# First stage of an audio tower: each batch written out, the sixth tile's values moved to the batch's end, three products in other PSUM banks

## The diff under test

The loops over b are unrolled on all engines. `values(b, 5)` moves from the next step to the end of its own step, behind the transposes `make` 4 and 5; its normalised residual and statistics on DVE (`finish`, `stats`, `collect`) move with it. The fifth tile's values get bank 1, and `make` 4 gets bank 0. The normalised rows xn get two buffers, and their copy xn_kept on POOL goes. On POOL, the sum hb = resid + beta of a batch now waits until x2 of the batch before is written.

```diff
-        xn = sb("xn", [TILE, TILES, D])
-        xn_kept = sb("xn_kept", [TILE, 2, TILES, D])
+        xn = sb("xn", [TILE, 2, TILES, D])
...
-        ps_out = ps[0:TILE, 5, 0:D]
+        ps_out = [ps[0:TILE, 1 if i == 4 else 5, 0:D] for i in range(TILES)]
...
         def make_bank(n):
-            return {1: ps_close, 5: ps[:, 3, :], 7: ps[:, 2, :]}.get(n, ps_make)
+            return {1: ps_close, 4: ps[:, 0, :], 5: ps[:, 3, :], 7: ps[:, 2, :]}.get(n, ps_make)
+
+        def xn_tile(b, i):
+            return xn[:, bass.ds(b % 2, 1), i, :].rearrange("p a d -> p (a d)")
...
-                wait(pe, make_read, MAKES * b + (0, 0, 1, 3, 4, 4, 6, 6)[n])
+                wait(pe, make_read, MAKES * b + (0, 0, 1, 3, 3, 3, 6, 6)[n])
...
-                if i == 0:
-                    pe.wait_ge(make_read, MAKES * (b + 1))
+                if i < 2:
+                    pe.wait_ge(make_read, MAKES * b + (MAKES - 1 if i == 0 else MAKES))
...
-                if i == TILES - 1 and not (isinstance(b, int) and b == BATCH - 1):
-                    pe.wait_ge(v_ready, b + 2)
                 pe.wait_ge(probsT_ready, n + 1)
-                wait(pe, y_ready, n)
+                if i != 4:
+                    wait(pe, y_ready, n - (i == 5))
                 for j in range(i + 1):
-                    mm = pe.matmul(ps_out, probsT[:, j, :],
+                    mm = pe.matmul(ps_out[i], probsT[:, j, :],
...
-                    if i == 0 and has_close:
-                        values(b - 1, TILES - 1)
...
-                if has_attend and has_close:
-                    pe.wait_ge(probsT_ready, TILES * (b + 1))
-                for n in (4, 5, 6, 7):
-                    if has_make:
-                        make(b + 1, n)
-                    if has_close and n < 7:
-                        close(b - 1, n - 4)
+                if has_make:
+                    make(b + 1, 4)
+                    make(b + 1, 5)
+                if has_attend:
+                    values(b, TILES - 1)
+                for n in range(3):
+                    if has_close:
+                        close(b - 1, n)
+                    if has_make and n < 2:
+                        make(b + 1, 6 + n)
...
-            with pe.Fori(2, BATCH - 1) as b:
+            for b in range(2, BATCH - 1):
                 step(b, True, True, True)
...
             def step(b, has_make, has_attend, has_close):
-                if has_close:
-                    c = b - 1
-                    wait(pool, h2_ready, TILES * c)
-                    pool.tensor_tensor(hb[:], T.resid[:, bass.ds(TILES * c, TILES), :],
-                                       bet[:, :].unsqueeze(1).to_broadcast([TILE, TILES, D]), ALU.add).then_inc(hb_ready, 1)
-                    rsqrt(ve2_done, b, rs2, ve2, rs2_done)
                 if has_make:
                     rsqrt(ve1_done, b + 2, rs1, ve1, rs1_done, nm1, shift1)
                 if has_close:
                     rsqrt(ve3_done, b, rs3, ve3, rs3_done)
-                if has_make:
-                    pool.wait_ge(xn_ready, PAIRS * (b + 2))
-                    pool.tensor_copy(xn_kept[:, bass.ds((b + 1) % 2, 1), :, :].rearrange("p a i d -> p (a i) d"), xn[:])\
-                        .then_inc(xn_kept_ready, 1)
+                if has_attend:
+                    wait(pool, x2_ready, PAIRS * b)
+                    wait(pool, h2_ready, TILES * b)
+                    pool.tensor_tensor(hb[:], T.resid[:, bass.ds(TILES * b, TILES), :],
+                                       bet[:, :].unsqueeze(1).to_broadcast([TILE, TILES, D]), ALU.add).then_inc(hb_ready, 1)
+                    rsqrt(ve2_done, b + 1, rs2, ve2, rs2_done)
...
-                    if has_close and i == 0:
-                        finish(b - 1, TILES - 1)
...
+                if has_attend:
+                    finish(b, TILES - 1)
+                    stats(lambda t: y_tile(b, t), (TILES - 1,), st2)
+                    collect(st2, mv2, ve2, ve2_done)
                 if has_make:
                     if not has_attend:
                         dve.wait_ge(weights_loaded, 16 * LOADS)
```

More of the change, by code:

```diff
@@ L232, in conv_and_causal_attention @@
         xn_ready = sem("xn_ready")
-        xn_kept_ready = sem("xn_kept_ready")
         v_done, v_ready = sem("v_done"), sem("v_ready")
@@ L251, in wait @@
         def wait(eng, semaphore, value):
-            if not isinstance(value, int) or value > 0:
+            if value > 0:
                 eng.wait_ge(semaphore, value)
         def make_bank(n):
-            return {1: ps_close, 5: ps[:, 3, :], 7: ps[:, 2, :]}.get(n, ps_make)
+            return {1: ps_close, 4: ps[:, 0, :], 5: ps[:, 3, :], 7: ps[:, 2, :]}.get(n, ps_make)
+        def xn_tile(b, i):
+            return xn[:, bass.ds(b % 2, 1), i, :].rearrange("p a d -> p (a d)")
         def x_rows(b):
@@ L286, in step @@
                 if has_make:
-                    if not (isinstance(b, int) and b == BATCH - 2):
+                    if b < BATCH - 2:
                         src = x_rows(b + 2)
@@ L293, in step @@
                     c = b - 1
-                    row, tile = sp.snap(SEQ * c), sp.snap(TILES * c)
+                    row, tile = SEQ * c, TILES * c
                     sp.wait_ge(x2_ready, PAIRS * (c + 1))
@@ L304, in _ @@
             step(1, True, True, True)
-            with sp.Fori(2, BATCH - 2) as b:
+            for b in range(2, BATCH - 2):
                 step(b, True, True, True)
@@ L335, in make @@
                     for i in (2 * g, 2 * g + 1):
-                        mm = pe.transpose(bank[:, 128 * (i % 2):128 * (i % 2) + TILE], xn[:, i, :], T.ident[0:TILE, 0:TILE])
+                        mm = pe.transpose(bank[:, 128 * (i % 2):128 * (i % 2) + TILE], xn_tile(b, i), T.ident[0:TILE, 0:TILE])
                 else:
@@ L357, in project_v @@
                 wait(pe, probsT_ready, TILES * b)
-                wait(pe, y_ready, TILES * b - 1)
+                wait(pe, y_ready, TILES * b)
                 for i in range(TILES):
@@ L388, in turn_probs @@
                     wait(pe, close_read, CLOSES * (b - 1))
-                    if not (isinstance(b, int) and b == BATCH - 1):
+                    if b < BATCH - 1:
                         pe.wait_ge(make_read, MAKES * (b + 1) + PAIRS)
@@ L462, in norm @@
                 act.wait_ge(rs_done, b + 1)
-                first = act.snap(TILES * b)
+                first = TILES * b
                 for t in range(TILES):
-                    step = act.activation(to[:, t, :], T.resid[:, bass.ds(first + t, 1), :].rearrange("p a d -> p (a d)"),
+                    step = act.activation(to(t), T.resid[:, bass.ds(first + t, 1), :].rearrange("p a d -> p (a d)"),
                                           ACT.Identity, bias=shift[:, t:t + 1], scale=rs[:, t:t + 1])
@@ L483, in step @@
                     if has_make and i == 4:
[L484 to L488, removed]
+                        wait(act, y_ready, TILES * b)
+                        norm(b + 1, lambda t: xn_tile(b + 1, t), rs1, shift1, rs1_done, xn_ready)
+                for n in (4, 5):
+                    if has_make:
                         move_pair(make_done, MAKES * (b + 1) + n + 1, xnT, make_bank(n), n - 3, make_read)
-                    if has_make and n >= 6:
+                for n in (6, 7, 8):
+                    if has_close:
+                        move_pair(close_done, CLOSES * (b - 1) + n - 5, x2T, ps_close, n - 6, close_read)
+                    if has_make and n < 8:
                         columns = slice((n - 6) * HALF, (n - 5) * HALF)
@@ L495, in step @@
                             .then_inc(make_read, 1)
-                    if has_close and n < 7:
-                        move_pair(close_done, CLOSES * (b - 1) + n - 3, x2T, ps_close, n - 4, close_read)
                 if has_make:
@@ L512, in _ @@
             step(1, True, True, True)
-            with act.Fori(2, BATCH - 1) as b:
+            for b in range(2, BATCH - 1):
                 step(b, True, True, True)
@@ L562, in _ @@
             step(1, True, True, True)
-            with pool.Fori(2, BATCH - 1) as b:
+            for b in range(2, BATCH - 1):
                 step(b, True, True, True)
@@ L621, in finish @@
                 if i == 0:
-                    dve.wait_ge(xn_kept_ready, b + 1)
+                    dve.wait_ge(xn_ready, PAIRS * (b + 1))
                 dve.wait_ge(pv_done, n + 1)
-                dve.scalar_tensor_tensor(y_tile(b, i), ps_out, row_inv[:, i:i + 1],
-                                         xn_kept[:, bass.ds(b % 2, 1), i, :].rearrange("p a d -> p (a d)"),
+                dve.scalar_tensor_tensor(y_tile(b, i), ps_out[i], row_inv[:, i:i + 1], xn_tile(b, i),
                                          ALU.mult, ALU.add).then_inc(y_ready, 1)
@@ L629, in close @@
                 if i == 0:
-                    stats(lambda t: y_tile(b, t), (TILES - 1,), st2)
-                    collect(st2, mv2, ve2, ve2_done)
```

(2 more changed lines are left out.)

## The computation

```python
h = _L0_tok_ref(x, L0_tok_weight, L0_tok_bias)        # 9 taps, 64 -> 128 channels
h = h + _L0_attn_ref(_layernorm(h, axis=-1), ...)     # causal softmax, then y = x + o, norm, gamma, beta
h = h + _L0_ffn_ref(_layernorm(h, axis=-1), ...)      # expert choice
h = h + _L1_attn_ref(_layernorm(h, axis=-1), ...)     # sigmoid attention, 8 heads
h = h + _L1_ffn_ref(_layernorm(h, axis=-1), ...)      # top-1 of 8 experts
```

## Baseline

| what | value |
|---|---|
| time, median of 3 runs | 1052.92 us (1052.36 to 1054.49) |
| the profiled execution's own time | 1050.92 us |
| its span | 1049.2 us |
| PE busy over the span | 807.4 us (77%) |
| DVE, ACT, POOL busy | 551.3, 534.5, 452.9 us |
| first stage: from the start to the last logits copy and its store | about 280 us |
| PE's granted clock at 106 to 108, 108 to 110, 110 to 112, 112 to 114 us | 1.00, 0.70, 0.50, 0.94 |
| PE busy in the same four stretches of 2 us | 0.43, 1.04, 1.88, 2.00 us |

### Its profile

The page is one execution under the profiler, slowest core; times in us unless marked ns, Lnnn a source line. Parts: engine busy times, 40 slices in busy tenths (PEclk is TensorE's granted clock), DMA queues, the critical chain, the costliest instruction groups (busy, mean ns, idle before and its releaser), DMA issues. The chain is left out here.

```text
span 1049.2 us, 29074 instructions
## 1 busy us (share of the span) xinstructions
PE 807.4 (77%) x10491; PEld 609.3 (58%) x10492; DVE 551.3 (53%) x2145; ACT 534.5 (51%) x1002; POOL 452.9 (43%) x450
## 2 busy tenths in 40 slices
PE   3989888887210689777752599999999999489996
PEld 3777666665100266554441266776777765278995
DVE  1477666676378644433112345666566553545554
ACT  1444445553000123222211499999999999256663
POOL 2121122221200478888873221844854736424443
PEclk9999999998655599989885699999999999789999
DMA  2281111101220334444332653634544452123331
GB/s 55 58 215 46 46 30 45 40 15 32 58 7 0 77 62 65 66 71 69 58 35 42 155 157 69 143 107 103 125 116 115 103 128 58 43 85 89 93 90 35
DMA packets 73164, 78.79 MB, mean 75 GB/s; under 512 B 19611, under 2 KB 61467, under 8 KB 73059
## 3 DMA queue, kind: packets, MB, share of 16 engines
q1 hardware_dynamic: 53251, 58.03, 22.2%
q0 software_dynamic: 19136, 17.96, 9.5%
q10 hardware_dynamic: 672, 1.34, 0.5%
HBM read 46.89 MB, written 30.83 MB: 74 GB/s over the span
## 5 line engine op out<-in xcount | busy, mean ns | idle before, releaser
L1438 ACT ACTIVATE d_weights<-d_ps 125x750 f32<-125x750 f32 x384 | 284.5, 794 | 33.2 <-PE d_ps L1273 23.1
L1273 PE MATMUL d_ps<-d_qs,d_ks 96*32 96x375 bf16 (+1 forms) x3072 | 196.5, 328 | 13.2 <-DMA d_qs<-split_q 12.4
L1365 PE MATMUL d_ps<-d_weights,d_v_wide 125*32 125x188 f32 (+2 forms) x2944 | 190.7, 330 | 0.0
L537 POOL TENSOR_TENSOR rs<-ve,minus_half 125x6 f32<-125x6 f32 x24 | 32.5, 1354 | 199.7 <-DVE ve L587 199.7
L1365 PEld LDWEIGHTS d_ps<-d_weights,d_v_wide 125*32 125x32 f32 x2944 | 94.5, 111 | 30.7 <-ACT d_weights L1438 0.5
L981 POOL DMA_INDIRECT residual_rows<-c_ys,c_ids_out x64 | 101.5, 1586 | 24.0 <-issue 20.7
L1273 PEld LDWEIGHTS d_ps<-d_qs,d_ks 96*32 96x32 bf16 (+1 forms) x3072 | 76.4, 96 | 58.6 <-issue 20.0
L1507 POOL DMA_INDIRECT moe_rows<-d_rows,d_place x48 | 59.0, 1229 | 115.2 <-DVE d_place L1672 78.5
L970 POOL DMA_INDIRECT c_xs<-x_rows,c_ids x64 | 63.6, 994 | 80.9 <-DVE c_ids L1078 65.9
L1056 ACT ACTIVATE c_hT<-c_ps,c_b 128x512 f32<-128x512 f32 x64 | 44.0, 687 | 96.0 <-PE c_ps L1019 95.7
L1920 POOL DMA_INDIRECT out<-e_out,e_token x54 | 52.4, 971 | 74.5 <-DVE e_out L2023 74.2
(11 more groups left out here) (277 smaller groups left out, 1589.5 us busy)
## 6 DMA issues: line engine op xcount, KB each, us to landing
e_rows<-moe_rows SPq DMA_DIRECT2D x54, 128.5 KB, 2.1
split_k<-d_parts SPq DMA_DIRECT2D x8, 562.5 KB
d_ks<-split_k SPq DMA_DIRECT2D x16, 281.2 KB
d_qs<-split_q SPq DMA_DIRECT2D x15, 281.2 KB
c_w<-L_ffn_W SPq DMA_DIRECT2D x16, 256.0 KB, 3.1
split_q<-d_parts SPq DMA_DIRECT2D x7, 562.5 KB, 3.9
xpad<-x SPq DMA_DIRECT2D x16, 187.5 KB, 3.2
x_rows<-x SPq DMA_DIRECT2D x8, 375.0 KB
```

What stands on the lines that cost most here:

```text
L1273: mm = pe.matmul(out[c:end], lhsT[:, c:end], rhs, tile_position=(0, c), **flags)
L1365: mm = pe.matmul(ps_ao[half][32 * j:32 * j + 32, columns], v_wide[:, i, GROUP_HEADS * g + j, :], weights[:, s % WEIGHT_RING, j, columns], ...
L1438: act.activation(weights[:, s % WEIGHT_RING, 2 * u:2 * u + 2, :], ps_scores[u], ACT.Sigmoid, scale=HEAD_D ** -0.5)\
```

## Forecast, written ahead of the run

The prediction took PE to limit the first stage, idling only at the seam between batches. It summed 10 us over seven steps, 6 at the stage's end and 1 for the clock: 17 us less, so 1036 us, range 1028 to 1044.

## Measured

Run time went down by 2.2%.

The time fell from 1052.64 us (median of 4 runs, 1051.05 to 1054.49) to 1029.62 us (1027.46 to 1031.10): a ratio of 0.9777, 95% interval 0.9761 to 0.9793, or 23.0 us less. The profiled execution took 1027.46 us with a span of 1025.6 us.

The account below looks back on a forecast made before the run.

Parts of the forecast that it names:

- Writing out the loops, counted as nothing without a reason: Loops over the batches on all engines: unrolling was counted as nothing in the sum.
- The sixth tile's values fill the seam, 1.5 us a step: First-stage seam on PE: 1.7 us of moved work fills most idle time; steps gain 1.5 us, 10 us over seven.
- the wait for the copy goes: Transposes of xn at the seam: own banks let both run before ACT's copy, removing a 1.6 us wait.
- x2 without hb beside it, a wait of 1.2 us to go in every step: PE before x2's transposes: x2 falls from 3.77 to 1.63 us without POOL's hb, so the 1.2 us wait should go.
- The fifth tile's own bank, 0.2 us a step: Seam: values start earlier, but the transpose behind still waits for ACT's normalisation; this bank alone gives some 0.2 us.
- The last batch's values 6 us earlier: First stage's end: the last sixth tile's values, put ahead of the closing work, start about 6 us earlier, gaining 6 us.
- The half clock, 1 us: PE after its idle seam: a shorter gap could avoid some time at granted clock 0.50, for 1 us.
- Slower by 28 us through queues at the seam: Seam queues: PE waits 2 us more in seven steps, half clock adds 2 each; about 1064 us; slower given 0.03.

## Afterwards

### Why the total came out right and its parts did not

The prediction gave 1036 us with a range of 1028 to 1044; the time was 1029.62 us. It forecast 17 us less and 23.0 came. The forecast was right on the direction and within its range, but partly by luck. Its 1.5 us a step came, from causes that it had not counted or had given to others; the loops, counted as nothing, and the half clock, counted as 1 us, gave more; and only the 6 us at the stage's end came for the reason given.

**The main cause.** Two things make up the gain. (The seam, below, is the turn from one batch to the next in a step, where PE waits.) A step of the first stage takes 28.11 us instead of 30.19, through the loops written out and through the new order of the seam, not through the moved values. And the stage's end is 10.8 us shorter, about half of it because the last batch's sixth tile no longer waits behind the closing work. The change was added in steps; five steps are counted between the third and the eighth time that POOL writes shift, which it does once in each step, and the end from there to the last logits copy:

| kernel | gain in time | five steps | the stage's end |
|---|---|---|---|
| before | | 150.97 us | 54.86 us |
| the loops over the batches written out | 5.8 us | 144.21 us | 54.05 us |
| also xn in two buffers, hb behind x2 | 9.1 us | 143.82 us | 52.10 us |
| also the new order of the seam on PE and ACT, and the banks | 14.2 us | 139.32 us | 49.87 us |
| also the sixth tile's values at the end of their own step | 23.0 us | 140.55 us | 44.04 us |

In the last two columns the four parts are worth 7.6, 2.3, 6.7 and 4.6 us, in the times 5.8, 3.3, 5.1 and 8.8. The two ways differ by up to 4 us, because the time outside these stretches varied too, in code behind the stage, which no part changed, by more than 5 us; the single parts are known no better than that. With only the last batch's values put back behind the closing work the gain was 16.7 us, so that place alone is worth 6.3 us of time. Either way no one part makes up most of the result; the largest are the last batch's values, the loops, and the order of the seam.

**Writing out the loops, counted as nothing without a reason: the term that failed.** It was worth 5.8 us. The rows of before could have told: the looped steps had an "issue" in front of DVE's instructions, in which DVE waited for nothing that the profile shows, 6.1 us in all from 60 to 240 us, against 2.0 us when the loops were written out. DVE is busy little more than half of the span, but at the seam PE waits for it. A looped step at the full clock took 29.60 us, one written out 28.44. In the looped one PE waited 1.65 us before the fifth tile's values, until DVE had read those of the fourth (y), and 1.15 us for x2; written out, 1.08 us for y, and at the other place 0.30 us for ACT and not for x2. From DVE's maximum of the sixth tile's scores to its write of v, the seam, it was 11.15 and 10.20 us. Ahead of that, the scores lay ready for 1.29 and 0.80 us before DVE took their maximum. Besides, of five steps three had a stretch at half clock in the loop and one without it, which comes to about 2.5 us (an estimate from the lengths of the steps: 3.6 us over 29.60 in the three, 1.2 us over 28.44 in the one). That the gaps on DVE are what makes PE wait is read from these rows and was not tested by itself, and whether they go to the loop's branch or to addresses held in registers was not separated.

**The sixth tile's values fill the seam, 1.5 us a step: the size was right and the reason wrong.** Of the sum's 17 us this held 10. A step at the full clock did fall by 1.5 us, from 29.60 to 28.11 on average. But with the values left in the next step and all else changed, five steps took 139.32 us, and with them moved 140.55: the move itself costs 0.25 us a step. The prediction took 1.7 us of work out of the start of the next step and put it into idle time at the seam, and did not ask what would run there otherwise. With the waits gone, the closing work moves up into the same time, and the work that is moved only trades places with it. The step got its 1.5 us from the loops (0.6 to 1.2 us) and from the order of the seam, about 0.5 us at the full clock (28.34 us on average in the old order, 27.86 in the new). That order puts the transposes of xn ahead of ACT's copy of the probabilities (they waited up to 1.6 us for it before, and then at most 0.4 us for ACT's normalisation), and the scores after the first half of q and k. That the wait for the copy goes was in the prediction, which gave it to the banks; with the old banks and the new order the step was as short.

**x2 without hb beside it, a wait of 1.2 us to go in every step: right about x2, wrong about the wait.** x2 fell from 3.77 to 1.63 us. The Trainium skill says, on the page SBUF — State Buffer, section Who interferes with whom, that VectorE in a mode that uses two ports shares a port pair with GpSimd, and that whichever comes first holds it for the whole instruction. The trace agrees as far as it goes: x2 was 2.14 us longer while POOL's copy and sum, 0.82 and 1.81 us, ran beside it, and beside the sum alone one of its six instructions took 1.83 us where their median was 0.33; which mode VectorE was in, no row shows. But with hb put back beside x2 and the rest of the change kept, x2 took 3.11 us and five steps took 140.64 us against 140.55. The transposes wait for ACT, and x2 has time to spare. In the steps of before PE waited 5.9 us for x2 in all, and 2.0 us already with the loops written out. When hb then went behind x2, in the old order of the seam, these 2.0 us went as well, and five steps took 143.82 us instead of 144.21.

**The fifth tile's own bank, 0.2 us a step: nothing could be measured.** With both banks put back the step stayed at 28.11 us, and the time was 1030.28 us, within the spread. The wait for y came back, 1.09 us instead of 0.83 for the copy. In the kernel after, the first transposes behind the fifth tile's values waited 0.37 us for ACT's normalisation, as the prediction said.

**The last batch's values 6 us earlier: right.** They start 0.05 us after their copy instead of 6.29 us. With them alone put back, the gain was 16.7 us instead of 23.0, and the stage ended 5.4 us later. Of that some 1.3 us are a lowered clock, in the logits' products that then stood ahead of them (2.87 us instead of 1.53).

**The half clock, 1 us: too small.** Before, the granted clock of PE fell from 1.00 to 0.50 (2.4 to 1.2 GHz) after the seam in several steps; in one of them PE had been busy 0.43 of 2 us just before it. Looped steps with such a fall took 30.44 to 31.47 us, the one without 29.60. After the change the clock is 1.00 from 60 to 240 us. The rows of both traces, before and after:

```profile
60.00:240.00 180.00, 153.31 (x1054) 127.31 (x1053) 126.68 (x475) 86.72 (x230) 41.16 (x36) 0.96 0.21 51
```

```profile
60.00:240.00 180.00, 158.55 (x1108) 128.97 (x1107) 125.00 (x523) 91.34 (x245) 37.23 (x31) 1.00 0.21 51
```

Behind the first number, the stretch, stand its length, the busy time of PE, PEld, DVE, ACT and POOL, then PE's clock. Over the three steps with a fall from 103.24 to 225.28 us (31.47, 30.53 and 30.44 us) this is 1.87 + 0.93 + 0.84 = 3.6 us, not 1. It is no fifth part of the gain: with the loops written out one such step was left of the three, with xn and hb changed as well there were two, and none with the new order of the seam, whether the values were moved or not.

**Slower by 28 us through queues at the seam: it did not happen.** That rival had the closing work queue behind the values, PE wait 2 us more in each step and the half clock follow for 2 us more. A step with the values moved was 0.25 us longer than one without, not 4, and the clock stayed at 1.00 from 60 to 240 us.

What stays open: from the last logits copy to the end of the program the profiles took 768.2 to 774.0 us, in code that no kernel changed, so differences of 2 us between two kernels are not settled by these runs. Up to the third write of shift the profiles differ by up to 2.2 us (72.86 to 75.08), which is laid to no part. The part of the xn buffers was not run alone, and the order of the seam was not taken apart further.

### What to carry to other kernels

Before work is moved into idle time, ask what else could run there once the waits are gone: here the transposes and closing products took the place, and the moved work earned something only at the end, where nothing else stood behind it. Treat an engine's idle time marked "issue" inside a loop as a cost to be placed, also on an engine that is idle half of the time, by looking at the points of the step where another engine waits for it. When a change bundles an unrolled loop with a new order, time the unrolled loop by itself first.

### What the runs showed of the hardware

Writing out loops of four to five passes was worth 5.8 us of 1052, with the same work in the same order: PE, DVE, ACT and POOL did as many counted instructions as before, and the profile counts 618 fewer instructions in all (29074 to 28456). DVE's unexplained gaps fell from 6.1 to 2.0 us over the same 180 us. The length of x2 (six instructions on 125x128 values) was 1.63 us alone, 3.11 us beside a POOL sum of 1.81 us, nearly all of the difference in one of the six instructions (1.83 us, median 0.33), and 3.77 us beside that sum and a POOL copy of 0.82 us.
